# Norm statistics from accumulator outputs, squares on ScalarE, and new orders of work, in a cross-attention and FFN kernel on 8 cores

## Chip, cores, metric

One Trainium2 chip, 8 cores, each with its own 4 of the 32 sequences and no traffic between them. The time is that of the device in microseconds (us) of the slowest core, from launch to end; the median of three runs is given. The span is the time from the first to the last instruction of a core in the profiled execution.

## What is computed

Per sequence x is [64, 512] and ctx is [64, 512]. After a layer norm of x over the last axis:

```
q, k, v = Wq^T xn, Wk^T ctx, Wv^T ctx          (8 heads of 64 channels, 512 positions)
q = softmax over channels / 8 ; k = softmax over positions
out = Wo (context^T q) + bo ;   context = k v^T per head
x1 = x + g * 8 * out / max(|out|, 1e-12)       (norm over the 64 channels)
h  = layernorm(layernorm(x1)) * gamma + beta
h  = gelu(quant(h) quant(w1)^T + b1)
y  = x1 + quant(h) quant(w3)^T + b3            (quant: int8 steps by row maximum / 127)
```

## The kernel before

Each core works on four blocks b (one sequence each) and, for the FFN, on two groups g of two sequences, 128 rows by 512. TensorE (PE), VectorE (DVE), ScalarE (ACT), GpSimd (POOL) and SyncE (SP) each have one queue, whose order is written out by hand as a list of calls at the end of each engine's function; helpers of the same name on different engines wait for each other by semaphores. Nothing is planned at run time: a call that waits holds everything behind it on its engine.

For block b, PE makes eight raw products, `guard(b, n)` (L1097), n < 4 for k and n >= 4 for q, into two banks of A. DVE takes the negative maximum of each, `maximum(b, n)` (L737, L739). PE spreads them over rows, `k_row` and `q_rows` (L1106, L1113), ACT copies them from bank X into the operands, and `logits(b, n)` (L1135 to L1139, two matmuls each) makes the products again in B with the maxima subtracted. ACT takes `exp(b, n)` (L488). `kv(b, j)` (L1150) contracts exp(k) with ctx, ACT copies G (`kv_copy`), `m_rows(b)` (L1162, 16 small matmuls) applies Wv and Wo, and DVE scales the result into Mblk (`m_sums`, `m_normalise`, L745, L755). `attend(b, j)` (L1180, 8 matmuls) gives every head's part of out for 128 positions, with the sums of exp(q) in extra columns; DVE inverts them (`head_sums`, L764) and multiplies (`divide`, L771) into V. The 8 heads are added in three halving steps t1, t2, t3 by POOL (`halve`, L320 to L324; `halve_last` for position blocks 0 and 1 of b = 3) and by DVE (`heads_last`, L782 to L790) for position blocks 2 and 3 of b = 3. That gives Y.

The split of x, ctx and the weights into a rounded and a rest part (fp32r) is ACT's (`prep_c`, `prep_q`, `c_again`, `q_again`) and POOL's or DVE's (`c_lo`, `q_n`, `q_lo`, `wk_lo`, `wq_lo`).

Sum of squares: ACT squares a block of Y at once (`square(b)`, L520, 128x256) and DVE adds over channels (`squares_sum(b)`, L824, 128x256 to 128x4); for b = 3 DVE does both (`squares_last`, `squares_sum_last`, L815, L820). The inverse square root is a chain of small DVE steps, `rsqrt(k, ...)` (L663 to L683), with k = p0, p1, p2 for the norm of x, n0, n1, n23 for the heads' norm, r0, r1 for the FFN norm. `normalise(b)` (L831) scales Y, PE turns it back (`residual_transpose(g)`, L1218, into X), and `ffn(g, ...)` on DVE goes through these steps:

```
x1   = X * g8 + x                      L848
bn, aggr: mean and variance of x1      L850, L853
x1g  = (x1 - mean) * gamma             L857
z    = x1g * r + beta                  L860
amax1, s1, inv1: row maximum, its 127th, inverse   L871, L878, L880
```

Then z is rounded (group 0 by ACT, `first_round`, L526; group 1 by DVE in halves, L884), turned by PE (`ffn_transpose`, L1241), copied (`transposed`, L530, and `tr`, L875), multiplied (`ffn_bias`, L1259, and `ffn_matmul`, L1275), scaled (`u`, L895), put through Gelu on ACT, and the same again with w3 (`amax2`, `s2`, `inv2`, `round2`, `f`). The weights are scaled and rounded by POOL (`weight_rows`, L344), turned by PE (`weight_transposes`, L1194), and copied by ACT (`weight_copy`, L498). All of these rotate through the one bank X in a fixed order. ACT has one load of function tables ahead of its first activation (L451) and one ahead of the first Gelu (`gelu_table`, L536). `keep_warm(stage, n)` (L1287) issues n matmuls on a tile of zeros, whose product nobody reads.

The one way in which the orders bind engines together: each semaphore counts steps, as in

```
if j == 0:
    pe.wait_ge(m_v, 3 * b + 3)
    pe.wait_ge(exp_a, 8 * b + 8)
```

of `attend`, and `pool_done` counts all of POOL's steps in the order of `POOL_STEPS`.

## Time and profile before

| | us |
|---|---|
| median of 3 runs | 99.39 (98.93 to 99.69) |
| the profiled execution | 99.22 |
| its span, slowest core (4) | 97.5 |
| spans of the 8 cores | 95.7 to 97.5 |
| busy: PE, DVE, ACT, POOL | 92.6, 79.1, 53.3, 52.5 |

PE's 92.6 include the matmuls on zeros. A row of a timeline or of the chain gives the start in us from the span's start, a duration in us, the engine, the line and the operation; "x4" is four instructions merged in one row. PE's matmuls overlap, so its steps are read from one start to the next. A row of the groups by line gives the count, the busy time in us, the mean in ns of one, and the idle time before them.

### The profile page before, as it was taken

How to read it: one execution, taken by the hardware profiler on the slowest of the kernel's cores; microseconds unless marked ns; L12 is line 12 of the kernel's file. 1: busy time of each engine (PE TensorE's matmuls, PEld its weight loads, DVE VectorE, ACT ScalarE, POOL GpSimd, SP SyncE). 2: the span in 40 equal slices, each digit the busy share in tenths (PEclk: the TensorE clock that was granted, in tenths of full speed). 3: DMA queues.
4: the chain of work that ended last, by engine and by line, in shares of the span. 5: the costliest groups of instructions: out<-in, count | busy, mean ns of one | idle time of the engine just before them, and what ended most of it. 6: DMA issues, size and time to landing. Idle time of an engine off the chain costs nothing.

```text
span 97.5 us, 1716 instructions; the slowest of 8 cores (95.7 to 97.5 us)
## 1 busy us (share of the span) xinstructions
PE 92.6 (95%) x563; PEld 59.8 (61%) x563; DVE 79.1 (81%) x226; ACT 53.3 (55%) x93; POOL 52.5 (54%) x72
## 2 busy tenths in 40 slices
...
GB/s 29 247 212 279 321 289 354 283 343 128 3 0 0 0 0 245 188 3 7 0 0 0 0 7 0 0 0 0 0 0 7 3 0 0 0 0 0 0 108 108
DMA packets 3178, 7.71 MB, mean 79 GB/s; under 512 B 482, under 2 KB 994, under 8 KB 2786
## 3 DMA queue, kind: packets, MB, share of 16 engines
...
q8 instruction: 4, 0.07, 0.3%
...
## 4 chain that ended last, share of the span: by engine, by line
PE 58%; DVE 26%; DMA 8%; issue 4%; SPq 3%; ACT 0%; DVEq 0%
PE G L1150 11%; PE U L1180 10%; DMA x_rows<-x 8%; PE A L1097 7%; PE U L1287 5%; PE B L1135 3%; PE B L1138 3%; PE B L1136 3%; PE B L1139 3%; DVE V L771 3%; PE A L1259 2%; PE G L1162 2%; PE A L1275 2%; DVE z L857 2%; DVE x L848 2%
## 5 line engine op out<-in xcount | busy, mean ns | idle before, releaser
L1150 PE MATMUL G<-Ek,cT 128*65 128x512 f32 x32 | 16.2, 593 | 0.0
L1287 PE MATMUL U<-warm 128*128 128x512 bf16 x63 | 16.1, 380 | 0.0
L1180 PE MATMUL U<-Mblk,Eq 128*128 128x130 f32 x112 | 15.3, 278 | 0.4 <-DVE Mblk L755 0.3
L1180 PEld LDWEIGHTS U<-Mblk,Eq 128*128 128x128 f32 x112 | 14.2, 190 | 2.2 <-DVE V L771 0.6
L488 ACT ACTIVATE Eq<-B 128x512 f32<-128x512 f32 x16 | 9.2, 594 | 6.7 <-PE B L1139 6.5
L488 ACT ACTIVATE Ek<-B 128x512 f32<-128x512 f32 x16 | 9.2, 589 | 4.3 <-PE B L1136 4.2
L739 DVE TENSOR_REDUCE nmq<-A 128x8 bf16<-128x512 f32 x16 | 10.8, 686 | 1.0 <-PE A L1097 0.9
L737 DVE TENSOR_REDUCE nmk<-A 128x1 bf16<-128x512 f32 x16 | 10.5, 673 | 0.5 <-PE A L1097 0.3
L771 DVE TENSOR_TENSOR V<-U,rs 128x512 f32<-128x512 f32 x14 | 9.6, 688 | 0.2
L1287 PE MATMUL G<-warm 128*128 128x512 bf16 x24 | 8.4, 495 | 1.3 <-DVE magic L900 1.3
L1287 PEld LDWEIGHTS U<-warm 128*128 128x128 bf16 x63 | 6.0, 98 | 5.8 <-issue 0.8
L320 POOL TENSOR_TENSOR t<-V 128x512 f32<-128x512 f32 x6 | 7.7, 1276 | 3.1 <-DVE V L771 2.9
L1097 PE MATMUL A<-cS,wkS 128*128 128x512 f32 x16 | 9.0, 584 | 0.2 <-DVE nmk L737 0.2
L1138 PE MATMUL B<-qS,wqS 128*128 128x512 f32 x16 | 7.7, 480 | 0.0
L1135 PE MATMUL B<-wkS,cS 128*128 128x512 f32 x16 | 7.6, 473 | 0.0
L498 ACT ACTIVATE wT<-X,magic 128x1024 bf16<-128x1024 f16 x4 | 4.5, 1113 | 4.7 <-PE X L1194 4.7
L764 DVE RECIPROCAL rs<-U 128x8 f32<-128x8 f32 x14 | 2.9, 204 | 5.0 <-PE U L1180 4.8
L1097 PE MATMUL A<-wqS,qS 128*128 128x512 f32 x16 | 6.2, 425 | 0.7 <-DVE nmq L739 0.7
L298 POOL TENSOR_TENSOR cS<-c_rows,cS 64x512 fp32r<-64x512 f32 x3 | 3.8, 1281 | 4.8 <-ACT cS L451 4.6
L1139 PE MATMUL B<-qA,wqA 72*128 72x512 f32 x16 | 6.3, 396 | 0.0
L1136 PE MATMUL B<-wkA,cA 65*128 65x512 f32 x16 | 6.3, 394 | 0.0
L357 POOL TENSOR_TENSOR xr<-x,ffn_rows 128x512 f32<-128x512 f32 x2 | 2.9, 1430 | 6.3 <-DVE sc L878 6.2
...
## 6 DMA issues: line engine op xcount, KB each, us to landing
...
ffn_rows<-rowsB SPq DMA_DIRECT2D x1, 1024.0 KB, 11.8
...
```

The source lines that it names most:

```text
L488: act.activation(dst, B[n % 2][:, :], ACT.Exp).then_inc(exp_a, 1)
L737: ins = dve.tensor_reduce(nmk[:, b, n, GUARD:KK], guard_bank(i), AX, ALU.max, negate=True)
L739: ins = dve.tensor_reduce(nmq[:, b, n - 4, GUARD:KQ], guard_bank(i).rearrange("p (h d) -> p h d", h=H), AX, ALU.max, negate=True)
L771: dve.tensor_tensor(V[j // 2][:, j % 2, :, :].rearrange("p (q h) c -> p q h c", q=NP), u_buffer(b, j)[:, :].rearrange("p (q s) -> p q s", ...
L1097: pe.matmul(guard_bank(i), lhsT, rhs, start=True, stop=True).then_inc(guard_t, 1)
L1135: pe.matmul(bank, cS[b][:, cols], wkS[:, :], start=True, stop=False)
L1136: last = pe.matmul(bank, cA[b][:, cols], wkA[b % 2][:, :], start=False, stop=True)
L1138: pe.matmul(bank, wqS[:, cols], qS[b][:, :], start=True, stop=False)
L1139: last = pe.matmul(bank, wqA[:, cols], qA[b][:, :], start=False, stop=True)
L1150: last = pe.matmul(G[0:KK, :], cT[:, b, j, :], Ek[b % 2][:, j, :], start=j == 0, stop=j == NJ - 1)
L1180: last = pe.matmul(bank[:, q * UW:q * UW + MW], Eq[b][:, q, j * P:(j + 1) * P], Mblk[b % 2][:, q, :], start=True, stop=True)
L1287: pe.matmul(bank[:, 0:512], warm[:, 0:P], warm[:, :], start=True, stop=True)
```

## The change

Mean and variance of the FFN norm no longer come from bn_stats and bn_aggr: x1's own instruction also writes the sum of its row, `nm` makes minus the mean of it, and ACT squares x1 minus the mean with the row sum as a second output (`variance(g)`). The sums of squares over channels come the same way: `square(b)` is four activations of 128x64, each with its sum; for b = 3 ACT makes two (`square_last`) and DVE two, by one instruction with a sum each. `squares_sum`, `squares_last` and `squares_sum_last` go. The tile of squares has a part for every block, so that `square(b)` no longer waits for the sums before. `nm`, `x1g` and the chain of r follow from that.

All orders are written anew: SP issues the rows for the residual and the FFN behind w1; POOL's first steps and weight steps move; on ACT, `prep_q(0)` goes ahead of `exp(0, 0)` and group 0's first round ahead of the weight copies; on DVE, the whole p0 chain goes ahead of the second block's statistics, the p1 chain behind the q maxima, and group 0's x1 to inv1 between the last three quarters of block 2; on PE, `residual_transpose(0)` comes ahead of `attend(2, 2)`, group 0's transposes ahead of `attend(3, 2)` and its first product ahead of `residual_transpose(1)`. The matmuls on zeros stay the same in number. The leading spaces are cut below.

```diff
-FFN_V = [["x1", "bn", "aggr", "x1g", "z", "amax1", "s1", "inv1", "u", "amax2", "s2", "inv2", "f"],
-         ["x1", "bn", "aggr", "x1g", "z", "amax1", "s1", "inv1", "round1_0", "round1_1", "tr_0", "u_0", "u_1", "top_0", "part", "top_1",
+FFN_V = [["x1", "nm", "x1g", "z", "amax1", "s1", "inv1", "u", "amax2", "s2", "inv2", "f"],
+         ["x1", "nm", "x1g", "z", "amax1", "s1", "inv1", "round1_0", "round1_1", "tr_0", "u_0", "u_1", "top_0", "part", "top_1",
...
 sp.dma_start(xin[3][:, :], x2[3]).then_inc(x_in[3], 16)
-sp.dma_start(xr[0][:, :], xg[0]).then_inc(xr_in[0], 16)
 sp.dma_start(cin[2][:, :], c2[2]).then_inc(c_in[2], 16)
 sp.dma_start(cin[3][:, :], c2[3]).then_inc(c_in[3], 16)
-sp.dma_start(ffn_rows[:, :, :], rowsB).then_inc(ffn_in, 16)
-sp.dma_start(xr[1][:, :], xg[1]).then_inc(xr_in[1], 16)
 sp.dma_start(Aext[C:KK, 0, 0:C], bo.rearrange("(a c) -> a c", a=1)).then_inc(bo_in, 16)
 sp.dma_start(g8[:, :], g2).then_inc(g_in, 16)
 sp.dma_start(fw_raw[0][:, :, :], w1).then_inc(w_in[0], 16)
+sp.dma_start(xr[0][:, :], xg[0]).then_inc(xr_in[0], 16)
+sp.dma_start(xr[1][:, :], xg[1]).then_inc(xr_in[1], 16)
+sp.dma_start(ffn_rows[:, :, :], rowsB).then_inc(ffn_in, 16)
...
-    if b:
-        act.wait_ge(n2_v, n2_at(b - 1))
-    act.activation(sq[:, :, :], Y[b // 2][:, :, b % 2, :], ACT.Square).then_inc(square_a, 1)
+    for j in range(NJ):
+        act.activation(sq[:, b, j, :], Y[b // 2][:, j, b % 2, :], ACT.Square, accum_out=n2[:, b, j:j + 1]).then_inc(square_a, 1)
+
+def square_last():
+
+    for j in range(POOL_BLOCKS):
+        act.wait_ge(pool_done, pool_at(f"t3_{NB - 1}_{j}"))
+        act.activation(sq[:, NB - 1, j, :], Y[NG - 1][:, j, 1, :], ACT.Square, accum_out=n2[:, NB - 1, j:j + 1]).then_inc(square_a, 1)
+
+def variance(g):
+
+    act.wait_ge(ffn_v[g], ffn_at(g, "nm"))
+    act.activation(u[g][:, :], x1[g][:, :], ACT.Square, bias=fmv[:, g, 1:2], accum_out=fmv[:, g, 2:3]).then_inc(variance_a[g], 1)
...
-a_copy(0)
+prep_q(0)
 exp(0, 0)
-prep_q(0)
+q_again(0)
 a_copy(1)
 exp(0, 1)
 prep_c(1)
-q_again(0)
 exp(0, 2)
 c_again(1)
+exp(0, 3)
+a_copy(0)
+q_rows(0)
+prep_c(2)
 prep_q(1)
-exp(0, 3)
-prep_c(2)
-q_rows(0)
...
 exp(2, 3)
 weight_copy(0, 0)
 exp(2, 4)
 inverses_copy(0)
+kv_copy(2)
 exp(2, 5)
-kv_copy(2)
 exp(2, 6)
 k_row(3)
 exp(2, 7)
-q_again(3)
 exp(3, 0)
+square(1)
 exp(3, 1)
-square(1)
 exp(3, 2)
 q_rows(3)
 exp(3, 3)
+variance(0)
+exp(3, 4)
 kv_copy(3)
-exp(3, 4)
 exp(3, 5)
 exp(3, 6)
 exp(3, 7)
+first_round(0)
+weight_copy(0, 1)
...
 square(2)
-weight_copy(0, 1)
+diagonal(0, 0)
+transposed(0, 0, 0)
 weight_copy(1, 0)
+transposed(0, 0, 1)
+square_last()
 weight_copy(1, 1)
 gelu_table()
-first_round(0)
...
-            dve.wait_ge(n2_v, n2_at(int(k[-1])))
+            dve.wait_ge(square_a, {"n0": NJ, "n1": 2 * NJ, "n23": 3 * NJ + POOL_BLOCKS}[k])
+            if k == "n23":
+                dve.wait_ge(square_v, NJ - POOL_BLOCKS)
...
-            ins = dve.tensor_scalar(w, fmv[:, int(k[1]), 1:2], (1.0 + EPS) * grow, EPS * EPS * grow, ALU.mult, ALU.add)
+            dve.wait_ge(variance_a[int(k[1])], 1)
+            ins = dve.tensor_scalar(w, fmv[:, int(k[1]), 2:3], (1.0 + EPS) * grow / N, EPS * EPS * grow, ALU.mult, ALU.add)
...
-def squares_last(part):
...
+    dve.wait_ge(heads_v[j - POOL_BLOCKS], 3)
+    y = Y[NG - 1][:, j, 1, :]
+    dve.scalar_tensor_tensor(sq[:, NB - 1, j, :], y, 1.0, y, ALU.mult, ALU.mult, accum_out=n2[:, NB - 1, j:j + 1]).then_inc(square_v, 1)
 
 def normalise(b):
 
...
-            ins = dve.scalar_tensor_tensor(x1[g][:, :], X[:, :], g8[:, 0:1], xr[g][:, :], ALU.mult, ALU.add)
-        elif name == "bn":
-            ins = dve.bn_stats(fst[:, g, :], x1[g][:, :])
-        elif name == "aggr":
-            dve.memset(gap[:, NB + g:NB + g + 1], 0.0)
-            ins = dve.bn_aggr(fmv[:, g, :], fst[:, g, :])
+            ins = dve.scalar_tensor_tensor(x1[g][:, :], X[:, :], g8[:, 0:1], xr[g][:, :], ALU.mult, ALU.add,
+                                           accum_out=fmv[:, g, 0:1])
+        elif name == "nm":
+            ins = dve.tensor_scalar(fmv[:, g, 1:2], fmv[:, g, 0:1], -1.0 / N, None, ALU.mult)
         elif name == "x1g":
             if g == 0:
                 dve.wait_ge(ffn_in, 16)
-            ins = dve.scalar_tensor_tensor(z[g][:, :], x1[g][:, :], fmv[:, g, 0:1], gammaB[:, :], ALU.subtract, ALU.mult)
+            ins = dve.scalar_tensor_tensor(z[g][:, :], x1[g][:, :], fmv[:, g, 1:2], gammaB[:, :], ALU.add, ALU.mult)
         elif name == "z":
...
 input_stats(0)
 maximum(0, 2)
+input_moments(0)
 maximum(0, 3)
-input_moments(0)
-rsqrt("p0", "w", "seed", "s")
-input_stats(1)
-rsqrt("p0", "q1")
-input_moments(1)
-rsqrt("p0", "q2", "r")
-rsqrt("p1", "w")
-rsqrt("p0", "y")
-rsqrt("p1", "seed")
+rsqrt("p0", "w", "seed", "s", "q1", "q2", "r", "y")
 input_shift("p0")
 q_n0()
-q_sel()
-rsqrt("p1", "s")
+input_stats(1)
 q_lo0()
-rsqrt("p1", "q1", "q2", "r", "y")
-input_shift("p1")
+input_moments(1)
+rsqrt("p1", "w")
 maximum(0, 4)
 maximum(0, 5)
 maximum(0, 6)
+rsqrt("p1", "seed")
 maximum(0, 7)
+rsqrt("p1", "s")
+q_sel()
+rsqrt("p1", "q1")
+maximum(1, 0)
+rsqrt("p1", "q2", "r")
+maximum(1, 1)
+rsqrt("p1", "y")
+input_shift("p1")
 input_stats(2)
-maximum(1, 0)
-maximum(1, 1)
+input_stats(3)
...
 head_sums(2, 0)
-divide(2, 0)
-squares_sum(1)
-rsqrt("n0", "r")
-head_sums(2, 1)
 rsqrt("n0", "y")
 rsqrt("n1", "seed")
-g_scale()
+divide(2, 0)
 rsqrt("n1", "sq")
+maximum(3, 7)
+rsqrt("n1", "s")
+normalise(0)
+rsqrt("n1", "q1", "q2", "r", "y")
+head_sums(2, 1)
+normalise(1)
 divide(2, 1)
-normalise(0)
-weight_inverse(1)
+ffn(0, "x1")
 head_sums(2, 2)
+ffn(0, "nm")
 divide(2, 2)
-rsqrt("n1", "s", "q1", "q2", "r", "y")
-normalise(1)
+ffn(0, "x1g")
+rsqrt("r0", "w", "seed")
+head_sums(2, 3)
+rsqrt("r0", "s")
+divide(2, 3)
+rsqrt("r0", "q1", "q2", "r", "y")
+ffn(0, "z")
 m_sums(3)
 m_normalise(3, 0)
-head_sums(2, 3)
-divide(2, 3)
 m_normalise(3, 1)
-ffn(0, "x1", "bn")
+ffn(0, "amax1", "s1", "inv1")
 head_sums(3, 0)
-ffn(0, "aggr")
 divide(3, 0)
-ffn(0, "x1g")
 head_sums(3, 1)
-rsqrt("r0", "w")
 divide(3, 1)
 head_sums(3, 2)
-squares_sum(2)
 divide(3, 2)
+head_sums(3, 3)
 heads_last(2, 4)
-head_sums(3, 3)
+divide(3, 3)
 heads_last(2, 2)
-divide(3, 3)
 heads_last(2, 1)
 heads_last(3, 4)
-rsqrt("r0", "seed")
 heads_last(3, 2)
-squares_last(0)
 heads_last(3, 1)
-rsqrt("r0", "s")
-squares_last(1)
-squares_sum_last(0)
-squares_sum_last(1)
-rsqrt("n23", "seed")
-rsqrt("r0", "q1")
-rsqrt("n23", "sq")
-rsqrt("r0", "q2")
-rsqrt("n23", "s")
-rsqrt("r0", "r")
-rsqrt("n23", "q1", "q2", "r")
-rsqrt("r0", "y")
-rsqrt("n23", "y")
-ffn(0, "z")
+square_last(2)
+square_last(3)
+rsqrt("n23", "seed", "sq", "s", "q1", "q2", "r", "y")
 normalise(2)
 normalise(3)
-ffn(0, "amax1")
-ffn(1, "x1")
-ffn(0, "s1")
-ffn(1, "bn")
-ffn(0, "inv1")
-ffn(1, "aggr")
+ffn(0, "u")
+ffn(1, "x1", "nm")
+ffn(0, "amax2")
+ffn(1, "x1g")
 rsqrt("r1", "w")
-ffn(1, "x1g")
-rsqrt("r1", "seed", "s", "q1", "q2", "r", "y")
-ffn(1, "z", "amax1", "s1", "inv1")
-ffn(0, "u")
-ffn(1, "round1_0", "round1_1")
-ffn(0, "amax2")
-ffn(1, "tr_0")
-ffn(0, "s2", "inv2")
-ffn(1, "u_0", "u_1", "top_0", "part", "top_1", "s2", "inv2", "round2_0", "round2_1")
+ffn(0, "s2")
+rsqrt("r1", "seed", "s", "q1", "q2", "r")
+ffn(0, "inv2")
+rsqrt("r1", "y")
+ffn(1, "z", "amax1", "s1", "inv1", "round1_0", "round1_1", "tr_0", "u_0", "u_1", "top_0", "part", "top_1")
+ffn(1, "s2", "inv2", "round2_0", "round2_1")
 ffn(0, "f")
 ffn(1, "tr_1", "f_0", "f_1")
...
 a_products()
+keep_warm("start", 1)
 logits(0, 0)
-keep_warm("start", 2)
 logits(0, 1)
-kv(0, 0)
+keep_warm("start", 1)
 logits(0, 2)
-keep_warm("head", 1)
 guard(0, 4)
 guard(0, 5)
-kv(0, 1)
+kv(0, 0)
 guard(0, 6)
 logits(0, 3)
 guard(0, 7)
-kv(0, 2)
+kv(0, 1)
 guard(1, 0)
 guard(1, 1)
 q_rows(0)
+kv(0, 2)
+guard(1, 2)
 kv(0, 3)
-guard(1, 2)
 logits(0, 4)
+logits(0, 5)
 guard(1, 3)
 m_rows(0)
 keep_warm("head", 1)
-logits(0, 5)
...
 attend(2, 0)
 kv(3, 0)
+guard(3, 7)
 logits(3, 2)
+attend(2, 1)
+q_rows(3)
+kv(3, 1)
 logits(3, 3)
-attend(2, 1)
-kv(3, 1)
-q_rows(3)
+residual_transpose(0)
+attend(2, 2)
 kv(3, 2)
-attend(2, 2)
+logits(3, 4)
+attend(2, 3)
 kv(3, 3)
-logits(3, 4)
 logits(3, 5)
+logits(3, 6)
 m_rows(3)
-attend(2, 3)
-logits(3, 6)
 logits(3, 7)
-residual_transpose(0)
+weight_transposes(0, 1)
 attend(3, 0)
 attend(3, 1)
+ffn_transpose(0, 0, 0)
 attend(3, 2)
 attend(3, 3)
-weight_transposes(0, 1)
+weight_transposes(1, 0)
 keep_warm("tail", 7)
-weight_transposes(1, 0)
-keep_warm("tail", 8)
+ffn_bias(0, 0)
+keep_warm("tail", 1)
 weight_transposes(1, 1)
-keep_warm("tail", 9)
+keep_warm("tail", 4)
+ffn_matmul(0, 0)
+keep_warm("tail", 2)
 residual_transpose(1)
-keep_warm("tail", 9)
+keep_warm("tail", 10)
 weight_scales(1)
-keep_warm("tail", 2)
-ffn_transpose(0, 0, 0)
+keep_warm("tail", 12)
+ffn_transpose(0, 1, 0)
 keep_warm("tail", 1)
-ffn_bias(0, 0)
 weight_inverses(1)
-ffn_matmul(0, 0)
-keep_warm("tail", 4)
-ffn_bias(1, 0)
+keep_warm("tail", 3)
 ffn_transpose(1, 0, 0)
 ffn_transpose(1, 0, 1)
-keep_warm("tail", 3)
+ffn_bias(1, 0)
+keep_warm("tail", 1)
 ffn_matmul(1, 0)
-keep_warm("tail", 3)
-ffn_transpose(0, 1, 0)
+keep_warm("tail", 1)
 ffn_bias(0, 1)
-keep_warm("tail", 1)
+keep_warm("tail", 5)
 ffn_matmul(0, 1)
 ffn_transpose(1, 1, 0)
```

## Rows read from the trace of the kernel before

**Rows 1.** Busy time of each engine in four stretches

```profile
20.00:30.00 10.00, 10.00 (x64) 6.45 (x62) 9.51 (x30) 7.96 (x14) 3.96 (x7) 1.00 0.27 107
...
50.00:60.00 10.00, 10.00 (x67) 7.42 (x66) 7.70 (x27) 5.90 (x11) 3.75 (x4) 1.00 0.01 2
60.00:70.00 10.00, 9.55 (x72) 7.26 (x71) 8.39 (x23) 4.25 (x8) 7.59 (x10) 1.00 0.00 0
70.00:80.00 10.00, 9.40 (x70) 5.89 (x69) 9.70 (x37) 4.83 (x5) 3.85 (x7) 1.00 0.01 2
```

**Rows 2.** The chain that ended last, in order of time

```profile
17.35 0.50 PE A L1097
...
26.64 0.90 PE U L1180 x8
...
28.00 0.23 PE A L1097
28.23 0.86 PE G L1150 x2
...
55.82 0.90 PE U L1180 x8
...
94.60 2.59 PE U L1287 x12
```

**Rows 3.** Timeline of DVE, the head

```profile
10.20 0.27 DVE L675 TENSOR_SCALAR re_p<-ry_p,rw_p 128x1 f32<-128x1 f32 x1
11.62 0.69 DVE L718 BATCH_NORM_STATS2 pst<-x_rows 128x6 f32<-128x512 f32 x1 [1.15 <-DMA x_rows<-x]
...
15.58 1.12 DVE L729 SCALAR_TENSOR_TENSOR nmr<-pmv,ry_p 128x1 f32<-128x1 f32 x1
16.62 2.66 DVE L739 TENSOR_REDUCE nmq<-A 128x8 bf16<-128x512 f32 x4
```

**Rows 4.** Timeline of POOL, the head

```profile
15.40 1.28 POOL L298 TENSOR_TENSOR cS<-c_rows,cS 64x512 fp32r<-64x512 f32 x1 [4.63 <-ACT cS L451]
```

**Rows 5.** Timeline of ACT, the head

```profile
12.70 0.60 ACT L488 ACTIVATE Ek<-B 128x512 f32<-128x512 f32 x1 [0.28 <-PE B L1136]
```

**Rows 6.** Timeline of DVE, from block 3's last maximum to the first scale of group 1

```profile
57.77 0.41 DVE L824 TENSOR_REDUCE n<-sq 128x4 f32<-128x256 f32 x1
...
68.59 0.20 DVE L764 RECIPROCAL rs<-U 128x8 f32<-128x8 f32 x1
...
73.48 0.68 DVE L771 TENSOR_TENSOR V<-A,rs 128x512 f32<-128x512 f32 x1
...
78.11 0.76 DVE L831 SCALAR_TENSOR_TENSOR Y<-ry_n,Y 128x256 f32<-128x256 f32 x2
...
79.68 0.75 DVE L848 SCALAR_TENSOR_TENSOR x<-X,g,xr 128x512 f32<-128x512 f32 x1 [0.22 <-PE X L1218]
...
85.76 0.16 DVE L880 RECIPROCAL inv<-sc 128x1 f32<-128x1 f32 x1
```

**Rows 7.** DVE's groups by line, each shape apart, x1g

```profile
L857 DVE SCALAR_TENSOR_TENSOR z<-x,fmv,ffn_rows 128x512 f32<-128x512 f32 x2 | 1.7, 835 | 0.0
```

**Rows 8.** ACT's groups by line, each shape apart

```profile
L451 ACT ACT_TABLE_LOAD x1 | 1.3, 1283 | 0.8 <-PEq L1489 0.8
L536 ACT ACT_TABLE_LOAD x1 | 1.3, 1283 | 0.0
L520 ACT ACTIVATE sq<-Y 128x256 f32<-128x256 f32 x3 | 1.3, 418 | 2.4 <-POOL Y L324 2.4
...
L526 ACT ACTIVATE x_rows<-x_rows,magic,inv 128x512 f32<-128x512 f32 x1 | 0.8, 814 | 0.3 <-DVE inv L880 0.3
...
L536 ACT ACTIVATE idle<-magic 128x1 f32<-128x1 f32 x1 | 0.2, 203 | 0.0
```

**Rows 9.** Timeline of PE, the tail

```profile
88.37 1.03 PE L1275 MATMUL A<-wT,hT 128*128 128x256 bf16 x8
...
92.11 0.27 PE L1241 MATMUL G<-ident,x_rows 128*128 128x128 f16 x2
```

More of the change, by code:

```diff
@@ L572, in _ @@
             exp(0, 7)
-            q_again(1)
+            c_again(3)
+            c_again(2)
             exp(1, 0)
             exp(1, 1)
+            q_again(1)
             exp(1, 2)
+            q_rows(1)
+            prep_q(3)
+            exp(1, 3)
             prep_q(2)
-            q_rows(1)
-            exp(1, 3)
             exp(1, 4)
-            c_again(2)
+            exp(1, 5)
             scales_copy(0)
+            q_again(3)
             kv_copy(1)
-            exp(1, 5)
             exp(1, 6)
-            prep_q(3)
             k_row(2)
             exp(1, 7)
+            q_again(2)
             exp(2, 0)
```

240 lines of the change are left out of this document (110 added, 130 removed), and 12 rows, old and new, of the table POOL_STEPS.

## The prediction

> **What bounds the kernel now.** Start with the busy time by stretches. From 20 to 60 us PE is busy 10.00 of 10 and DVE 9.51 falling to 7.70; from 70 to 80 DVE is at 9.70 and PE fills with matmuls on a tile of zeros [rows 1]. So there are three stages with different limits. The chain of waits says where they meet: to 17.35 it runs over the x rows and DVE's small steps, from there nearly unbroken over PE, past 26.64 and 55.82, until block 2's attends are done, and then over DVE [rows 2]. The timeline of each engine then gives the stations below.
>
> Head. DVE has finished the third step of block 0's reciprocal root at 10.47, then stands in front of `input_stats(1)` until x's second block lands at 11.62; a later small step (nmr, 128x1) takes 1.12 us, where a step of its size such as inv1 takes 0.16; the first q maximum starts at 16.62 [rows 3, 6]. The 1.12 us end at 16.70, when POOL's subtraction of 1.28 us, started at 15.40, ends too [rows 4]. The Trainium skill, page "SBUF — State Buffer", section "Who interferes with whom", says that a DVE instruction with two SBUF inputs contends with a GpSimd instruction that reads SBUF; the trace agrees, 1.12 against 0.16.
>
> Middle. PE is the bound and its work is fixed, so what counts is when it starts and what makes it wait.
>
> Tail. From the last divide (73.48) to group 1's first product (88.37) is one chain: heads' sums, squares, roots, normalise, transpose, x1, statistics, z, maximum, scale [rows 6, 9].
>
> **Stations.** I place the new order on six stations and give each its distance from the trace of before (span 97.5, run 99.22, so 1.72 lies around the span; the median of 99.39 is 0.17 above it). A guard matmul is 0.23 of PE, a kv 0.86, an attend 0.90, a warm matmul 2.59/12 = 0.22 [rows 2]; a pair of logits is two guards, 0.47.
>
> 1. Start of the dense part (guard(0,6), 17.35 before). The p0 chain now runs through ahead of `input_stats(1)`: third step at 10.20 for 0.27, then five small steps at 0.16 each (two of them overlap), so the shift is ready near 11.2. `prep_q(0)` moves ahead of exp(0,0) and is done at 12.1; `q_lo0` stands behind the statistics of x 1 (11.62 + 0.69) and is done at 12.9. Guard(0,4) is then held by exp(0,0), which one warm matmul and `prep_q(0)` push from 12.70 [rows 5] to 12.9: logits(0,2) at 13.5, guard(0,4) at 14.0, the first q maximum at 14.4 (16.62 before), guard(0,6) with a kv of 0.86 ahead of it at 15.3. That is 2.05 us earlier. The p1 chain falls behind the maxima, out of the way of POOL's subtraction, so the 1.12 goes too.
>
> 2. attend(0,0), 26.64 before. Not all of it survives: DVE now does after the q maxima what it did before them (p1, 0.9; two more statistics), and `kv_copy(0)` on ACT stands behind `prep_q(1)`, which waits for p1's shift near 19.7. m_rows(0) comes at 21.2 (guard order and two logits moved ahead are counted), attend(0,0) at 25.25 with one guard less done: 1.15 earlier. In the lower bound nothing survives, in the upper all 2.05.
>
> 3. attend(2,0), 55.82 before. Between, both orders hold the same PE work except guard(3,7), moved behind (-0.23). DVE is nearly full from 20 to 30 (9.51) but has 2.30 spare from 50 to 60 [rows 1] and loses `squares_sum(0)` (0.41, as its twin at 57.77 [rows 6]). I walked PE through it: its waits are exp and DVE's maxima, and are 0.2 to 0.3 shorter in all than before. I take 1.4 earlier, so 55.82 - 0.23 - 1.4 = 54.2; bounds 0.3 and 2.2 earlier.
>
> 4. `head_sums(3,0)`, 68.59 before, 12.77 behind attend(2,0). Here work is added: group 0's x1, its mean, x1g, the r0 chain and z move in front of `m_sums(3)`, and the transposes of the residual and of w1 ahead of attend(3,0). PE: four attends 3.6, four kv 3.44, six logits 2.8, guard, q_rows, two transposes and m_rows 2.0: 11.8. DVE: four divides at 0.61 (0.68 overlapped by 0.07), four sums 0.6, a maximum 0.6, two normalises 0.7, two chains of small steps at 0.9 and 1.24, x1 and z 1.5 (x1(1) took 0.75 [rows 6]), nm 0.15, x1g 0.835 [rows 7], the m steps 1.0, amax to inv 0.95: 10.9, so it fits under PE with 2.5 spare if its inputs come in time. attend(3,0) waits for m_rows (11.0), three DVE steps and 0.25: at 12.3; sums 1.1 later: 13.4 behind, 67.6. This stage gives back 0.65; without the cover it gives back all of the 3.5 us of DVE moved in.
>
> 5. Last divide, 73.48 before, 4.89 behind `head_sums(3,0)`. Between them stood aggr, x1g, a step of r0, `squares_sum(2)` and two stretched sums. Now only the first of the heads' sums stands ahead, but PE puts `ffn_transpose(0,0,0)` between attend(3,1) and (3,2), which waits for inv1(0) (done just before) and 0.81 of ACT (the 0.814 row of L526 [rows 8]). attend(3,2) starts 1.05 after the first sums, attend(3,3) 0.95 later, its sums 1.1 later, 0.5 more to the divide: 3.6. So 71.2.
>
> 6. Group 1's first product, 88.37 before, 14.89 behind the divide. DVE: the five last sums of heads follow each other with their latency, two squares with accumulator instead of squares and sums, then n23 without r0 between: normalise(3) ends 4.6 behind the divide, where it took 5.39 (the pair at 78.11 lasts to 78.87 [rows 6]). From x1(1) to inv1(1) it was 6.08; bn_stats (0.69, as on x [rows 3]) and aggr go, nm (0.15) comes, variance(1) on ACT lies beside amax2(0) and x1g(1), of which amax2 is new there: 5.7. But PE has its own order: attend(3,3), seven warm, bias, transposes, four warm, matmul(0,0), two warm come to 5.0 behind the divide before `residual_transpose(1)`, then 10 and 12 and 5 warm: 0.22 x 27 = 5.9, with transposes, scales, inverses and bias: product at 13.6 behind. DVE's rounding at 12.2 meets PE's transposes at 12.2. So 71.2 + 13.6 = 84.8, 3.55 earlier. The end is 97.5 - 88.37 = 9.13 behind before; one more warm matmul among five on the way to the last transposes (92.11, 3.74 behind [rows 9]) makes it 9.3: 94.1.
>
> **Unknown prices.** An accumulator output appears nowhere. Small squares on ACT (128x64): between the 0.20 of one element and the 0.418 of 256 [rows 8], I take 0.30, so `square(b)` is 1.2 for 0.42; it hides where ACT waits for PE, and costs 0.4 in the tail if each is 0.42 (`square_last` then ends at 2.9 behind the divide, wanted at 2.6). variance at 0.81 to 1.0. x1 with accumulator: 0 to 0.2 above 0.75, twice. And z(0), x1g(0) and the r0 chain move from a stretch with POOL at 3.85 of 10 to one with 7.59 [rows 1]; one stretched step of 0.4 to 0.9 is likely. For these together 0.5 (bounds -0.1 and 1.5). By the contention rule of the Trainium skill alone, every one of six two-input steps beside a POOL pass could stretch, some 1.5 us in place of 0.5. Sum: 94.1 + 0.5 + 1.72 + 0.17 = 96.5 us.
>
> ScalarE runs Square behind Gelu now, which the trace does not show. It shows Square between exps with no load of its own, and Identity (transposed, diagonal) behind Gelu without one; loads of 1.283 us come twice, ahead of the first activation and ahead of the first Gelu [rows 8]. The price is nothing, or two loads (rival c). The Trainium skill, page "ScalarE: Activation LUTs", section "Table sets: the hidden batching unit", says that functions come in sets and each switch of set costs a load; the trace agrees with its two.
>
> **Rivals.** (a) The moved group-0 work becomes the bound between 54 and 68: DVE's 2.5 of slack is gone through late squares(1) (POOL, then four ACT steps) and stretched steps, and PE waits for x1 and z instead. Then stage 4 gives back 2.5 to 3 instead of 0.65: 98.8, no change. For it: DVE in order, PE full. Against: 2.30 idle before in 50 to 60. (b) Slower: PE's queue now has `residual_transpose(0)` ahead of attend(2,2) and `ffn_transpose(0,0,0)` ahead of attend(3,2), so PE hangs on one chain POOL t3_1_1, ACT square(1), DVE n1, normalise, x1, nm, ACT variance(0) behind exp(3,3), r0, z, inv1, ACT first_round. Every us that it is late beyond the slack comes on top one for one; from 2.9 late on it is slower than before; at 4.5, some 101. Against: the squares of block 1 were summed at 57.77 [rows 6], 1.95 behind attend(2,0), and the new order wants them some 1.6 behind, which is tenths late and not whole microseconds. (c) Square after Gelu needs a table: one load of 1.283 ahead of variance(1), one back: about 1.0 and 1.0 uncovered, 98.5. (d) The gain of the head survives whole and no step stretches: 95.2. (e) The accumulators do nothing for time and all comes from the orders: the same 96.5, and seen by putting single parts back.
>
> **Chances.** Forecast 0.56, (a) 0.18, (b) 0.09, (c) 0.04, (d) 0.13. One per cent of the median, 0.99 us, is what a measurement here tells from nothing: under 98.4 is faster. Forecast and (d), and a little of (a) and (c), give 0.76; the rest of these 0.15 within; (b) 0.09 slower. Range 94.9 to 98.9.
>
> **What would show it.** Right: guard(0,6) near 15.3; attend(0,0) near 25.3; attend(2,0) near 54; head_sums(3,0) 13.4 behind; last divide near 71; product near 85; no third table load; small squares near 0.30. Wrong: PE waits over 0.5 at `residual_transpose(0)` or before attend(3,2); DVE idle behind PE's warm matmuls in the tail.

## The result, and the profile after

The changed kernel took 98.3 us (98.16 to 98.42, four runs), the kernel before 99.27 (98.93 to 99.69) beside it: a ratio of 0.990 with a 95% interval of 0.9858 to 0.9942, so 0.97 us faster. The interval leaves out 1, so the gain is real, but it is about the 0.99 us under which the forecast would speak of no change. Run again as `a_changed_again`: 0.9912 (0.9877 to 0.9947). The forecast was 96.5 us, a gain of 2.9: right in sign, about three times too large.

The view of cores puts core 4 last again, level with core 5, and 1.76 us lie around its span (1.72 before):

```profile
core 2: 94.9 us, clock 1.000
core 4: 96.4 us, clock 1.000
core 6: 94.8 us, clock 1.000
```

**The head.** Timelines of DVE, POOL and PE of core 4, after. They answer to [rows 3, 4] and to the 26.64 of [rows 2] (26.48 on the timeline of PE, where all stations below are read):

```profile
12.19 0.69 DVE L730 BATCH_NORM_STATS2 pst<-x_rows 128x6 f32<-128x512 f32 x1
12.92 1.62 DVE L726 TENSOR_TENSOR qS<-qn,qS 64x512 fp32r<-64x512 f32 x1
...
15.14 2.01 DVE L751 TENSOR_REDUCE nmq<-A 128x8 bf16<-128x512 f32 x3
...
20.10 0.16 DVE L741 SCALAR_TENSOR_TENSOR nmr<-pmv,ry_p 128x1 f32<-128x1 f32 x1
```

```profile
12.71 1.27 POOL L284 TENSOR_TENSOR wkA<-wk_raw,wkS 64x512 fp32r<-64x512 f32 x1
```

```profile
15.89 0.53 PE L1076 MATMUL A<-wqS,qS 128*128 128x512 f32 x1
...
25.86 1.06 PE L1159 MATMUL U<-Mblk,Eq 128*128 128x130 f32 x8
```

The small step that took 1.12 is back at 0.16, but `q_lo0` (qS) takes 1.62 us where it took 0.69 on all cores before. It lies over POOL's `wk_lo1` (12.71 to 13.98), and the first q maximum stands right behind it. On cores 1 and 7, where qS took 0.95 and 0.94, that maximum started at 14.70 and 14.47 us for 15.14 here.

**The middle's end.** PE has the rows of `m_rows(3)` done at 66.7, and attend(3,0) starts at 68.97. Between lie these rows of DVE and POOL, core 4:

```profile
65.17 0.52 DVE L689 SCALAR_TENSOR_TENSOR rt_r<-re_r 128x1 f32<-128x1 f32 x1
...
65.92 0.63 DVE L695 SCALAR_TENSOR_TENSOR ry_r<-rv_r,rt_r 128x1 f32<-128x1 f32 x1
66.66 1.24 DVE L857 SCALAR_TENSOR_TENSOR z<-z,ry_r,ffn_rows 128x512 f32<-128x512 f32 x1
67.83 0.17 DVE L757 RECIPROCAL rz<-G 128x4 f32<-128x4 f32 x1
68.03 0.88 DVE L767 TENSOR_TENSOR Mblk<-G,rz 64x256 f32<-64x256 f32 x2
...
70.17 0.21 DVE L776 RECIPROCAL rs<-U 128x8 f32<-128x8 f32 x1 [0.15 <-PE U L1159]
```

```profile
64.39 1.28 POOL L354 TENSOR_TENSOR xr<-x,ffn_rows 128x512 f32<-128x512 f32 x1
65.78 0.77 POOL L341 TENSOR_SCALAR c_rows<-c_rows,fw_inv,magic 128x512 f32<-128x512 f32 x1
66.63 0.73 POOL L319 TENSOR_TENSOR t<-t 128x256 f32<-128x256 f32 x1
67.44 0.78 POOL L321 TENSOR_TENSOR Y<-t 128x128 f32<-128x128 f32 x1
```

```profile
66.00 0.69 PE L1141 MATMUL G<-Aext,GTs 65*64 65x65 f32 x16
...
68.97 1.16 PE L1159 MATMUL U<-Mblk,Eq 128*128 128x130 f32 x8 [1.16 <-DVE Mblk L767]
```

Two small two-input steps of DVE end when POOL's steps end: 65.69 beside 65.67, 66.55 beside 66.55. Then z(0), stretched too (0.75 in the tail), stands in front of `m_sums(3)` for 1.24. PE waits 1.16 us. In some executions the granted clock of a core fell right behind such a wait, and that core set a longer time; a trace of it stands under `e4_fewer_zeros`. On core 2 the same steps stand just as close to POOL's (0.14 us behind the start of c_rows), and the second of them is not stretched, and z(0) less:

```profile
65.29 0.16 DVE L695 SCALAR_TENSOR_TENSOR ry_r<-rv_r,rt_r 128x1 f32<-128x1 f32 x1
65.57 0.91 DVE L857 SCALAR_TENSOR_TENSOR z<-z,ry_r,ffn_rows 128x512 f32<-128x512 f32 x1
```

**The tail.** DVE, ACT and PE of core 4, to be laid beside [rows 6, 8, 9]:

```profile
73.91 0.68 DVE L783 TENSOR_TENSOR V<-A,rs 128x512 f32<-128x512 f32 x1
...
79.35 0.75 DVE L847 SCALAR_TENSOR_TENSOR x<-X,g,xr 128x512 f32<-128x512 f32 x1
80.02 0.08 DVE L847 DVE_READ_ACCUMULATOR x<-X,g,xr 128x1 f32 x1
80.14 0.15 DVE L850 TENSOR_SCALAR fmv<-fmv 128x1 f32<-128x1 f32 x1
...
84.72 0.62 DVE L881 TENSOR_SCALAR z<-z,inv 128x256 f32<-128x256 f32 x2
```

```profile
71.77 0.24 ACT L516 ACTIVATE sq<-Y 128x64 f32<-128x64 f32 x1
71.91 0.19 ACT L516 ACTIVATION_READ_ACCUMULATOR sq<-Y 128x1 f32 x1
72.00 0.24 ACT L516 ACTIVATE sq<-Y 128x64 f32<-128x64 f32 x1
...
77.88 1.28 ACT L543 ACT_TABLE_LOAD   x1
...
80.33 0.72 ACT L527 ACTIVATE x_rows<-x,fmv 128x512 f32<-128x512 f32 x1 [0.33 <-DVE fmv L850]
80.96 0.19 ACT L527 ACTIVATION_READ_ACCUMULATOR x_rows<-x,fmv 128x1 f32 x1
```

```profile
85.21 0.81 PE L1266 MATMUL U<-warm 128*128 128x512 bf16 x3
85.85 0.28 PE L1220 MATMUL G<-ident,z 128*128 128x128 f16 x2
...
87.21 1.04 PE L1254 MATMUL A<-wT,hT 128*128 128x256 bf16 x8
```

An accumulator is a second instruction: 0.08 of DVE; 0.19 of ACT, most of which lies under the next square (they start 0.23 to 0.24 apart). No load stands between Gelu's and variance(1). DVE starts its rounding at 84.72 and PE its transposes only 1.13 later, since matmuls on zeros stand ahead.

**All cores.** The table is read from the PE and DVE timelines of all eight cores, lowest and highest (us). "hs" is `head_sums`, each later column a distance.

| kernel | attend(0,0) | hs(2,0) | to hs(3,0) | to last divide | to mm(1,0) | to last matmul |
|---|---|---|---|---|---|---|
| before | 24.64 to 26.48 | 55.08 to 56.94 | 11.65 | 4.89 | 14.90 | 8.82 |
| changed | 25.24 to 26.07 | 56.06 to 56.75 | 12.47 to 13.50 | 3.50 to 3.75 | 13.30 to 13.53 | 8.88 |

Before, the cores differ by 1.9 us, and all of it comes from the head; from hs(2,0) on they run in step. The rows of the prediction were those of the latest core. On core 0 x's second block had landed, no small step was stretched, and attend(0,0) began at 24.64, earlier than on any core of the changed kernel. The gain of the changed kernel lies in the tail: on core 4 hs(2,0) came 0.25 us earlier, the stretch from there to hs(3,0) took 1.83 more, and from there to the end it took 2.68 less. DVE of core 0, before, beside [rows 3]:

```profile
10.39 0.68 DVE L718 BATCH_NORM_STATS2 pst<-x_rows 128x6 f32<-128x512 f32 x1
...
14.51 0.16 DVE L729 SCALAR_TENSOR_TENSOR nmr<-pmv,ry_p 128x1 f32<-128x1 f32 x1
14.63 2.71 DVE L739 TENSOR_REDUCE nmq<-A 128x8 bf16<-128x512 f32 x4
```

### The profile page after: what moved, and what is told of

The parts are those of the page before. It is cut to its first block, busy times and chain, and to the rows that moved or that the text cites. A ratio compares the mean times of both kernels' runs of the same rounds, so it can differ in the third digit from the quotient of the medians.

```text
span 96.4 us, 1733 instructions; the slowest of 8 cores (94.8 to 96.4 us)
## 1 busy us (share of the span) xinstructions
PE 91.9 (95%) x558; PEld 59.7 (62%) x563; DVE 78.0 (81%) x221; ACT 57.8 (60%) x122; POOL 52.4 (54%) x72
## 4 chain that ended last, share of the span: by engine, by line
PE 72%; DVE 16%; POOL 6%; issue 5%; ACT 1%; POOLq 0%; DVEq 0%
PE U L1266 14%; PE G L1129 12%; PE U L1159 11%; PE A L1076 7%; DVE V L783 3%; PE B L1114 3%; PE B L1115 3%; PE G L1266 3%; PE B L1117 2%; PE B L1118 2%; PE A L1254 2%; PE A L1238 2%; DVE fw_am L808 2%; PE B L1254 2%; DVE Mblk L767 2%
## 5 line engine op out<-in xcount | busy, mean ns | idle before, releaser
L1266 PE MATMUL U<-warm 128*128 128x512 bf16 x59 | 15.2, 379 | 0.1
L1117 PE MATMUL B<-qS,wqS 128*128 128x512 f32 x16 | 9.1, 568 | 0.0
L359 POOL TENSOR_TENSOR xr<-xr,Ek 128x512 f32<-128x512 f32 x2 | 2.5, 1270 | 11.5 <-ACT Ek L505 11.5
L1076 PE MATMUL A<-wqS,qS 128*128 128x512 f32 x16 | 7.0, 472 | 0.9 <-issue 0.9
L1076 PE MATMUL A<-cS,wkS 128*128 128x512 f32 x16 | 7.7, 501 | 0.2 <-DVE cS L717 0.2
L304 POOL TENSOR_SCALAR qn<-x_rows,ry_p,nmr 64x512 f32<-64x512 f32 x3 | 2.3, 776 | 10.2 <-DVE nmr L741 6.5
L1266 PEld LDWEIGHTS G<-warm 128*128 128x128 bf16 x24 | 2.5, 119 | 5.3 <-issue 3.2
```

The costliest lines, as they stand in the source:

```text
L1076: pe.matmul(guard_bank(i), lhsT, rhs, start=True, stop=True).then_inc(guard_t, 1)
L1117: pe.matmul(bank, wqS[:, cols], qS[b][:, :], start=True, stop=False)
L1266: pe.matmul(bank[:, 0:512], warm[:, 0:P], warm[:, :], start=True, stop=True)
```

## The experiments

All ratios are to the kernel before on the same chip, with 95% intervals. Theories: C, steps of DVE with two inputs wait out POOL's passes; Q, the middle has no room, so what the head gains is waited away; L, the head's gain was only the latest core's bad luck. Besides the changed kernel again,

> The changed kernel itself, so that the next kernels have it on the same chip. Both theories: 0.98 to 1.00 us under the kernel before, ratio 0.990.

came first three kernels that each move one thing in it.

**e1_head_pool.**

```diff
-            wk_lo1()
             c_lo(1)
             memset("ones_c2", cA[2][C:KK, :].bitcast(F32), 1.0)
+            wk_lo1()
```

> Two theories of where the forecast gain went. C: it went to DVE steps with two SBUF inputs that stand still while POOL reads SBUF. Q: the new order simply holds more on DVE and PE than fits, and the stretched steps lie in slack. This kernel moves one POOL step (the subtraction for the second k operand, 1.27 us) behind ones_c2, so that POOL is idle while DVE subtracts the q of block 0 (1.62 us in the changed kernel). C: that step falls to 0.7 and guard(0,4) comes 0.7 to 0.9 us earlier; the whole is 0.4 to 0.8 us under the changed kernel. Q: the step falls too, but the end moves by less than 0.2 us.

Ratio 0.9973 (0.9939 to 1.0008), some 0.6 us behind the changed kernel. qS took 0.69 on every core and the first q maximum came about a microsecond earlier on core 4, but the stall had only moved, and attend(0,0) came at 25.75 to 26.57. Neither C's gain nor Q's "within 0.2" came. DVE and POOL, core 4:

```profile
17.12 1.53 DVE L705 CAST wqA<-hsel 8x512 fp32r<-8x512 f32 x1
```

```profile
17.12 1.26 POOL L284 TENSOR_TENSOR wkA<-wk_raw,wkS 64x512 fp32r<-64x512 f32 x1
```

This cast has one input, took 0.42 in the changed kernel and waited out the pass all the same. On core 7 it came first: it kept its 0.42, POOL's pass took 1.53 for 1.26, and the small two-input step behind the cast, rt_p, took 1.11. DVE and POOL, core 7:

```profile
17.25 0.42 DVE L705 CAST wqA<-hsel 8x512 fp32r<-8x512 f32 x1
17.70 1.11 DVE L689 SCALAR_TENSOR_TENSOR rt_p<-re_p 128x1 f32<-128x1 f32 x1
```

```profile
17.26 1.53 POOL L284 TENSOR_TENSOR wkA<-wk_raw,wkS 64x512 fp32r<-64x512 f32 x1
```

The Trainium skill, page "SBUF — State Buffer", section "Who interferes with whom", says that casts can enter a mode with two ports, and that whoever issues first holds the shared pair for its whole instruction: the trace agrees for the cast, on both cores. Of ry_r in the changed kernel, which kept its 0.16 on core 2 and took 0.63 on core 4 with the same 0.14 us between the starts, that alone doesn't tell why.

**e8_wk_early, e15_wk_early_again.** The same line moved the other way, to where POOL idles.

```diff
             memset("A2", Aext[C:KK, 1:H, 0:C], 0.0)
+            wk_lo1()
             wq_lo()
...
-            wk_lo1()
             c_lo(1)
```

> The changed kernel with GpSimd's subtraction of the last three blocks of the transposed keys (wk_lo1) moved up ahead of the queries' one, right behind the memset A2, to where GpSimd stands idle. In the changed kernel that pass ran 12.71 to 13.98 us beside VectorE's qS, which took 1.62 us; moved behind ones_c2 it ran at 17.12 and a cast of VectorE took 1.53 instead of 0.42. Theory C (the head is held by VectorE's steps that overlap GpSimd's pass): with the pass beside nothing, q_lo of block 0 takes 0.69, the cast 0.42, attend(0,0) starts near 25.0 instead of 25.75 in the mean of the cores, and the end comes 0.5 to 0.9 us earlier than in the changed kernel. Theory Q (the middle is full: what the head gives is waited away before head_sums(2,0)): attend(0,0) earlier, but the time within 0.2 us of the changed kernel's.

> The same kernel as e8_wk_early, of which only one undisturbed run was had: 97.37 us. Theory C: 97.3 to 97.8, that is 0.5 to 1.0 under the changed kernel. Theory Q: 98.1 to 98.4.

The first had too wide an interval to decide (0.9875, 0.9792 to 0.9959); the repeat took 97.5 us, 0.9828 (0.9778 to 0.9879). DVE and PE, core 4 of the second:

```profile
12.75 0.69 DVE L726 TENSOR_TENSOR qS<-qn,qS 64x512 fp32r<-64x512 f32 x1
...
14.05 2.01 DVE L751 TENSOR_REDUCE nmq<-A 128x8 bf16<-128x512 f32 x3
```

```profile
24.79 1.06 PE L1159 MATMUL U<-Mblk,Eq 128*128 128x130 f32 x8
```

attend(0,0) came at 24.79 to 25.36 on all cores, hs(2,0) at 55.15 to 56.20 (a mean of 55.9 for 56.4), and the end 0.8 us earlier by the ratios (0.9912 less 0.9828, of 99.3). C holds, Q falls: the middle carried it through. The same line moved with fewer zeros beside it (`e11_two` against `e4_fewer_zeros`) is worth 0.7.

**e2_pool_waits_z, e3_m_first.** e2 (POOL's list, first) and e3 (DVE's):

```diff
-            residual_bias(0)
+            pool.wait_ge(ffn_v[0], ffn_at(0, "z"))
             weight_rows(1, 3)
...
+            residual_bias(0)
             residual_scaled(0)
```

```diff
-            ffn(0, "z")
             m_sums(3)
             m_normalise(3, 0)
             m_normalise(3, 1)
+            ffn(0, "z")
```

> POOL's residual bias of group 0 goes to POOL's end and its last weight pass waits for DVE's z(0), so POOL is idle from about 64.4 to 66.4 us. C: the r0 chain and z(0) run in 2.0 us instead of 2.7 from the first to the last, m_sums(3) starts 1.1 us earlier, attend(3,0) near 67.9 and not 68.97, and the whole is 0.8 to 1.1 us under the changed kernel. Q: under 0.3 us.

> z(0) of group 0 goes behind m_normalise(3,1) on DVE, nothing else. Both theories: attend(3,0) comes 1.0 us earlier (near 67.9), but inv1(0) stays near 69.9, and with it the transposes that stand ahead of attend(3,2). C (the place in the queue only passes the delay on): 0.2 to 0.5 us under the changed kernel. Q, with PE's wait as the cost: the whole 1.0 us.

e2: 0.9954 (0.9926 to 0.9983), 0.4 us slower than the changed kernel where C had 0.8 to 1.1 faster. The stretch there is gone, hs(2,0) to hs(3,0) is 12.5 on all cores where it had been up to 13.5, but POOL's halves of block 3 come late (the last starts 1.67 us behind the last divide on core 4, for 0.46), and from the last divide to mm(1,0) it takes 14.65 for 13.4. e3: 0.988 (0.9834 to 0.9927), 98.15 us, 0.3 under the changed kernel as C had it; hs(2,0) to hs(3,0) 13.05 on all cores, and the last divide 4.07 behind that for 3.5 to 3.75. PE, DVE and POOL of core 4 are busy for 8.84, 8.60 and 8.48 of the 10 us from 60 to 70 in the changed kernel; what either edit took out of this place came back, in whole or in part, behind it.

**e4_fewer_zeros.** Fewer matmuls on zeros ahead of `ffn_transpose(0,1,0)` and `ffn_matmul(0,1)`.

```diff
-            keep_warm("tail", 12)
+            keep_warm("tail", 8)
...
-            keep_warm("tail", 5)
+            keep_warm("tail", 3)
```

> The changed kernel with fewer matmuls on zeros ahead of the last group's transposes (8 for 12) and ahead of its first ffn matmul (3 for 5). In the changed kernel VectorE has the rounded rows ready at 84.72 us and TensorE begins the transposes only at 85.85, as the zeros stand ahead. Theory Z (TensorE's own queue holds the end): 0.7 to 1.1 us faster than the changed kernel, the transposes starting within 0.2 us of the rounding. Theory K (the zeros hold the clock): the granted clock of 87 to 96 us falls to the lower level for part of it and the last matmuls take up to twice as long, so 0 to 2 us slower than the changed kernel.

0.9842 (0.9803 to 0.9882), 97.9 us, 0.7 under the changed kernel by the ratios: Z holds, K falls. mm(1,0) came 0.49 us sooner behind the last divide, the transposes start 0.50 behind the rounding's start for 1.13, and the granted clock stayed at 1.00 (2.4 GHz) on that core, and from 73 us on core 3. DVE and PE, core 4:

```profile
83.84 0.62 DVE L881 TENSOR_SCALAR z<-z,inv 128x256 f32<-128x256 f32 x2
```

```profile
84.34 0.27 PE L1220 MATMUL G<-ident,z 128*128 128x128 f16 x2
```

Core 3 of this trace shows what the middle's wait can cost beyond itself. First PE, then the busy times from 69 to 73 us, whose third number from the end is the granted clock:

```profile
68.84 1.99 PE L1159 MATMUL U<-Mblk,Eq 128*128 128x130 f32 x8 [1.16 <-DVE Mblk L767]
```

```profile
69.00:73.00 4.00, 4.00 (x24) 3.93 (x24) 2.10 (x7) 3.08 (x12) 2.60 (x5) 0.57 0.00 0
```

PE waited 1.16 us, and then the granted clock was 0.57 over 4 us, so mostly at 1.2 GHz and not 2.4: attend(3,0) took 1.99 for 1.16, and hs(3,0) came 14.30 behind hs(2,0) for 13.5. Core 0 of `e1_head_pool` and core 0 of `e8_wk_early` show the same behind waits of 1.18 and 1.19; on core 4 of the changed kernel, with 1.16 as well, the clock stayed at 1.00. No run shows what decides it. The zeros taken out stand later, and the two other traces have all of theirs. Four of the twelve executions of `e1_head_pool` had such a core; the others lie 0.45 us behind the changed kernel, not 0.6.

**e7_acc_only, e12_acc_pool_late, e5_bn_back.** What the accumulators are worth: in the old orders (e7: the diff of the change without its list of orders); in these with POOL's two passes of x1 + b3 held back (e12, first diff); and in the new orders with bn_stats and bn_aggr put back for both groups (e5; its second diff shows group 1), while the heads' squares keep their accumulators.

```diff
+            pool.wait_ge(ffn_v[1], ffn_at(1, "z"))
             residual_bias(1)
             residual_bias(0)
```

```diff
-            ffn(1, "x1", "nm")
+            ffn(1, "x1", "bn")
             ffn(0, "amax2")
-            ffn(1, "x1g")
+            ffn(1, "aggr", "x1g")
```

> The kernel before with all its orders kept, and only the sums moved: mean, variance and the heads' sums of squares come from accumulator outputs. Theory A (the sums are what shortens the tail): head and middle as before, so head_sums(2,0) within 0.3 us of before in the mean of the cores; from the last divide to mm(1,0) 13.6 to 14.1 us instead of 14.89; the time 0.6 to 1.1 us under before. Theory B (ScalarE's squares stand behind its copies in the old order, so head_sums waits for them): head_sums of each pair 0.3 to 0.6 us later for each of four groups, and the time within 0.5 us of before, or above it.

> The kernel before with only the sums moved to accumulator outputs, as in e7_acc_only, and GpSimd's two passes of x1 + b3 made to wait for group 1's z (they ran 80.15 to 83.09 us beside VectorE's x1g, 1.76 us for 0.75, and its rt_r, 0.55 for 0.15). Theory S (the accumulators' gain in the old order was eaten by these two stretched steps): x1g takes 0.75 and rt_r 0.15, inv1(1) comes 1.3 to 1.5 us earlier than in e7_acc_only, and mm(1,0) and the end 0.5 to 1.4 us. Theory N (the old order hides the accumulators' gain in any case): inv1(1) as early as that, but the time within 0.3 us of e7_acc_only, because TensorE's matmuls ahead of the transposes end no earlier.

> The changed kernel with all its orders kept, and mean and variance of the ffn norm from bn_stats and bn_aggr on VectorE again; the heads' squares keep their accumulators. Theory A: the accumulators of the ffn norm are worth what the tail gained, so from the last divide to mm(1,0) 14.3 to 15.0 us instead of 13.4, and the time 0.6 to 1.3 us over the changed kernel. Theory O (the tail gained by its orders, x1 and z placed earlier): from the last divide to mm(1,0) under 13.9 and the time within 0.4 us of the changed kernel.

e7: 0.9989 (0.9964 to 1.0015), nothing. A falls; B's time came, but not its late heads (hs(2,0) at 56.15 in the mean, 56.1 before). Its tail took 14.92 from the last divide to mm(1,0), as before, with x1g now over POOL's pass. DVE and POOL, core 4:

```profile
80.20 1.76 DVE L854 SCALAR_TENSOR_TENSOR z<-x,fmv,ffn_rows 128x512 f32<-128x512 f32 x1
...
82.56 0.55 DVE L689 SCALAR_TENSOR_TENSOR rt_r<-re_r 128x1 f32<-128x1 f32 x1
```

```profile
80.15 2.94 POOL L354 TENSOR_TENSOR xr<-x,ffn_rows 128x512 f32<-128x512 f32 x2 [6.27 <-DVE sc L875]
```

Before, the pass started at 80.60, beside bn_stats, which took one input and its 0.69 us (80.47); taking it away put the whole of the two-input step there instead. e12: 0.9939 (0.9909 to 0.997); x1g 0.75, x1(1) to inv1(1) 4.87 instead of 6.08, mm(1,0) at 14.17, so S at the low end of its size. Not all of this is the accumulators': before, too, x1g and rt_r of group 1 were stretched (0.93 and 0.74), by 0.76 us over the 0.75 and 0.16 of e12, which leaves about 0.45 of the 1.21 us to the accumulators, an estimate from these rows. The old kernel with only the pass held back was not run. e5: 0.9938 (0.9914 to 0.9963), 98.6 us, and 13.54 to mm(1,0): x1(1) to inv1(1) grew from 5.18 to 5.90, but PE's zeros covered most of it (mm(1,0) 0.24 later). So theory O: the new tail stands mostly by its orders.

**e9_new_head, e13_head_m, e14_head_m_wk.** The new head's order in front of the old kernel (e9: the change's diff of the lists, to the places named below); the same with this in DVE's list too (e13); and that with `wk_lo1` early, as in e8 (e14).

```diff
-            input_moments(3)
...
             m_sums(0)
-            maximum(1, 4)
-            maximum(1, 5)
             m_normalise(0, 0)
-            rsqrt("p2", "w", "seed")
+            input_moments(3)
+            maximum(1, 4)
             m_normalise(0, 1)
+            rsqrt("p2", "w", "seed")
+            maximum(1, 5)
```

> The kernel before, sums and middle and tail as they were, with the changed kernel's order of the head alone on all engines (VectorE up to the statistics of rows 3, ScalarE up to kv_copy(0), TensorE up to guard(1,6), GpSimd up to M1a, SyncE's loads). Theory G (the forecast: the order of the head gains 1.1 to 1.6 us that the middle carries on): attend(2,0) about 1.5 us earlier than before on every core, the time 97.8 to 98.3. Theory L (the gain that was read was the bad luck of the slowest core, whose statistics of rows 1 began 1.2 us later than core 0's): attend(0,0) at 25.2 to 26.1 on all cores where before has 24.6 to 26.5, the mean of the cores within 0.3 us of before, and the time 0 to 0.4 us under before.

> As e9_new_head (the kernel before with the changed kernel's head), and on VectorE the block after it too: maximum(1,4), maximum(1,5) and the moments of rows 3 behind m_normalise(0,0). In e9_new_head m_normalise(0,0) ran only at 25.92 us, behind two maxima for which VectorE had stood idle 0.88 and 0.45 us. Theory H (e9_new_head was late because its halves did not fit, not because of the head's order): attend(0,0) at 25.6 to 26.1 us as in the changed kernel, so 1.0 earlier, and the time 98.9 to 99.3. Theory I (the new order of the head costs time in itself): attend(0,0) stays above 26.5 and the time at about 100.

> As e13_head_m, with wk_lo1 early on GpSimd, where it stands beside nothing. Theory C (the order of the head is worth what was forecast, and GpSimd's pass beside q_lo of block 0 took it): qS takes 0.69 instead of 1.62 us, attend(0,0) starts at 24.8 to 25.2, head_sums(2,0) of the slowest core 0.7 to 1.0 us ahead of e13_head_m, the time 98.0 to 98.4. Theory L (before's slowest core was only unlucky, and the order gives nothing even without the pass): the time within 0.3 us of before.

1.0064 (1.0039 to 1.0089), 1.0135 (1.009 to 1.018) and 1.006 (1.0038 to 1.0083). G, L and H fall; I is left, though at least in part for a reason of the hybrid. PE's old order keeps `guard(1,7)` ahead of attend(0,0), where the changed kernel has it behind, and it waits for a q maximum: 0.32 us in e9, and 0.76 in e13, whose own edit puts that maximum later. PE, core 4 of e13:

```profile
26.23 0.50 PE L1096 MATMUL A<-wqS,qS 128*128 128x512 f32 x1 [0.76 <-DVE nmq L739]
```

attend(0,0) then starts at 26.8 to 27.8 us (e9: 26.3 to 27.3). The new head can't be priced alone by putting it before the old middle. But e13 and e14 differ in `wk_lo1` only, and by 0.75 us (1.0135 less 1.006): POOL's pass costs much the same in both surroundings. C's size for the step was right there, its time of 98.0 to 98.4 was not (99.72).

**e11_two, e10_three.** `wk_lo1` early and fewer zeros; and those with m first.

> The changed kernel with wk_lo1 early on GpSimd (as in e8_wk_early) and fewer matmuls on zeros in the tail (as in e4_fewer_zeros). Theory C: the two gains stand at different places and add up, so 0.9 to 1.5 us under the changed kernel, 96.9 to 97.5 us. Theory Q (they share their slack): no more than the better of the two alone, about 97.6 us or above.

> As e11_two, and with group 0's z behind m_normalise(3,1) on VectorE (as in e3_m_first). Theory C: from head_sums(2,0) to head_sums(3,0) 13.1 us on every core instead of 12.5 on some and 13.5 on others; the slowest core sets the time, so 0.1 to 0.4 us under e11_two. Theory Q: within 0.1 us of e11_two, or above it, as the cores that had 12.5 lose what the others gain.

97.23 us, 0.9773 (0.9743 to 0.9803), and 96.96 us, 0.9752 (0.9722 to 0.9781): the gains nearly add up (1.4% below the changed kernel for 0.8 and 0.7). The last is faster than both kernels, 1.6% below the changed one; its 0.2 us over `e11_two` are inside the intervals. z now waits behind; DVE of core 4 in `e10_three`:

```profile
66.34 0.18 DVE L757 RECIPROCAL rz<-G 128x4 f32<-128x4 f32 x1 [0.17 <-PE G L1141]
66.56 0.88 DVE L767 TENSOR_TENSOR Mblk<-G,rz 64x256 f32<-64x256 f32 x2
67.47 0.75 DVE L857 SCALAR_TENSOR_TENSOR z<-z,ry_r,ffn_rows 128x512 f32<-128x512 f32 x1
```

## Why the prediction was wrong

By its own steps, on core 4. The "before" of the first three is that of the chain, as the forecast took it:

| step | forecast | measured |
|---|---|---|
| 1, guard(0,6) | 15.3 | 15.89 |
| 2, attend(0,0) | 25.25 | 25.86 |
| 3, attend(2,0) | 54.2 | 55.13 |
| 4, head_sums(3,0) behind it | 13.4 | 15.04 |
| 5, last divide behind that | 3.6 | 3.74 |
| 6, mm(1,0) behind that | 13.6 | 13.30 |
| end of the span behind that | 9.3 | 9.19 |
| unknown prices | +0.5 | inside the rows above |

The steps miss by 0.93 at attend(2,0) and by 1.64 at step 4, 2.57 in all; 0.27 come back in the tail and 0.5 were set aside. That leaves 1.8, as between the span of 96.4 and the forecast's 94.1 + 0.5.

The step that failed is the term for unknown prices, "one stretched step of 0.4 to 0.9 is likely ... 0.5", and with it station 1, which put `q_lo0` at 12.9 done without asking where POOL's own list had put `wk_lo1`. Measured, stretched steps cost 0.8 us in the head and up to 1.0 in the middle (13.5 less 12.5), together some 1.8 in place of 0.5. Shown for the head: with that pass away qS takes 0.69 (done at 13.44, still not 12.9) and attend(0,0) comes at 24.79 to 25.36 (forecast 25.25), and 0.8 us of time comes back. The forecast looked at the one POOL pass that had hurt before and found it out of the way; the redone POOL order had another in its place. Behind it, re_n of the n0 chain took 1.19 on core 4 beside POOL's qS, and 0.11 on core 6. Further on, rt_n took 0.56 on core 4 and hs(2,0) came 1.56 behind attend(2,0); on core 2, where rt_n kept 0.16, it came 1.10 behind.

Station 4 was to give back 0.65. From hs(2,0) to hs(3,0), 11.65 before, three cores took 12.5 to 12.7 and five 13.5. By the forecast it would have been 12.3 (11.65 + 0.63). The first is near it, and the rest is mostly stretch: e2, which takes the passes away, has 12.5 on every core. "It fits under PE with 2.5 spare" was wrong in kind: the sum of DVE's work fits, but z(0) stood last in line in front of `m_sums(3)`, and PE waited 1.16 us. Rival (a) described this place; it put the loss at 2.5 to 3 us instead of 0.65, and on core 4 it was 2.3 (15.04 less 12.77). The result of 98.3 is nearer to (a)'s 98.8 than to the forecast.

The head's gain was taken from one core. On the latest core hs(2,0) moved from 56.94 to 56.75; on the mean of the eight it moved from 56.1 to 56.4, the wrong way. Other traces with the same two heads say the same and more: the old head has means of 56.15 twice and the latest core at 56.76 and 57.02 (e7, e12), the new one means of 56.62 to 56.66 and the latest core at 57.19 to 57.41 (`a_changed_again`, e4, e5). So L holds for the changed kernel as it is: its head gains nothing. It doesn't hold once POOL's pass is gone (56.05 to 56.31 on the latest core in e15, e11 and e10), so both causes have a part in it. What the new head's order is worth by itself stays open, as the three hybrids keep PE's old order around attend(0,0).

The distances of steps 5 and 6 and the end were near (3.6, 13.6, 9.3), but the mechanism of step 6 was not as told: DVE was to meet PE's transposes at 12.2 behind the divide. It began its rounding at 10.81 and PE its transposes at 11.94, so the zeros ahead of them set the 13.30, DVE idle behind them was one of the forecast's own signs of being wrong, and e4 got 0.7 us out of it. And that squares and statistics leave the chain is only a part of why it is shorter: all accumulators give nothing in the old orders (e7), up to 0.6 us there with POOL's pass held back (e12), and those of the FFN norm 0.3 in the new orders (e5, within both intervals). The heads' squares were not put back in the new orders. Rival (e) was close for what gain there was, though not for its 96.5. Rivals (b), (c) and (d) didn't come: PE didn't wait at `residual_transpose(0)` (60.54 us), there was no third load, and steps were stretched. On the load, the Trainium skill, page "ScalarE: Activation LUTs", section "Table sets: the hidden batching unit", says that a switch of set costs a load; here Square runs behind Gelu's load without another, so no switch was made.
